# Order of a head pair's state products and its 64 column products in the retention stage of a decoder layer

## What was changed

Within a pair, the three state products of chunks 1 to 3 are issued first and the eight 64 column products of chunks 0 to 3 after them. Before, each chunk's state product was followed by that chunk's two 64 column products. The number and the shapes of the products are the same. The flags that begin and end an accumulation move with them: only the first state product carries `start=True`, and the products of the last chunk carry `stop=True`.

```diff
                 bank = pret[p % 2]
+                for c in range(1, NC):
+                    ts = slice(c * P, (c + 1) * P)
+                    nc.tensor.matmul(bank[:, ts], state[:, c - 1, p, :], q_T[:, p, ts],
+                                     start=(c == 1), stop=False, skip_group_check=True)
                 for c in range(NC):
                     ts = slice(c * P, (c + 1) * P)
-                    if c:
-                        nc.tensor.matmul(bank[:, ts], state[:, c - 1, p, :], q_T[:, p, ts],
-                                         start=True, stop=False, skip_group_check=True)
                     for e in range(2):
                         rows = slice(e * HD, (e + 1) * HD)
                         h = 2 * p + e
                         last = nc.tensor.matmul(bank[rows, ts], v_tok[:, c, h * HD:(h + 1) * HD],
-                                                sc_T[:, h % 4, c, :], start=(c == 0), stop=True,
+                                                sc_T[:, h % 4, c, :], start=False, stop=(c == NC - 1),
                                                 skip_group_check=True)
                 last.then_inc(r_done, 1)
```

## The computation

```python
qkv = x @ wqkv.T                                   # 8 heads of 64
q, k = _xpos_rotary(q, k, s)
decay = jnp.where(nm >= 0, gamma ** nm, 0.0)       # nm = i - j
scores = jnp.einsum('bhid,bhjd->bhij', q, k) * decay
ret = jnp.einsum('bhij,bhjd->bhid', scores, v)
# norm of ret per head over tokens and features, gate mish(x @ wg.T), @ wo.T
```

## The kernel as it stood

| what | value |
| --- | --- |
| median of 3 runs (lowest to highest) | 1539.82 us (1539.76 to 1541.76) |
| the profiled execution: its span | 1540.0 us |
| TensorE matmuls busy (PE) | 1479.0 us, 96% |
| TensorE weight loads busy (PEld) | 1174.3 us, 76% |
| VectorE busy (DVE) | 820.7 us, 53% |
| ScalarE busy (ACT) | 393.8 us, 26% |
| GpSimd busy (POOL) | 236.5 us, 15% |
| chain that ended last: "issue" | 49% |

### One profiled run, no edit

The page is one execution under the profiler, slowest core; times in us unless marked ns, Lnnn a source line. Parts: engine busy times, 40 slices in busy tenths (PEclk is TensorE's granted clock), DMA queues, the critical chain, the costliest instruction groups (busy, mean ns, idle before and its releaser), DMA issues.

```text
span 1540.0 us, 19760 instructions
## 1 busy us (share of the span) xinstructions
PE 1479.0 (96%) x7376; PEld 1174.3 (76%) x7376; DVE 820.7 (53%) x1510; ACT 393.8 (26%) x676; POOL 236.5 (15%) x196
## 2 busy tenths in 40 slices
PE   6999999999999999766999999999999999999997
PEld 5778787878787878444878878878788787887885
DVE  4768687877777777968224224233242342432512
ACT  4313131314140404212312222222222222222221
POOL 4120202020203031426200101001010010010200
PEclk9999999999999999565999999999999999999999
DMA  6000202020202020839000101001010020020000
GB/s 231 28 1 1 82 0 82 0 82 0 82 0 82 0 77 16 221 95 210 30 1 9 57 0 65 0 0 65 0 34 30 0 65 0 0 65 0 27 1 27
DMA packets 40637, 67.95 MB, mean 44 GB/s; under 512 B 9184, under 2 KB 9312, under 8 KB 40448
## 3 DMA queue, kind: packets, MB, share of 16 engines
q1 hardware_dynamic: 40608, 67.56, 14.1%
HBM read 51.82 MB, written 15.73 MB: 44 GB/s over the span
## 4 chain that ended last, share of the span: by engine, by line
issue 49%; POOL 3%; DVE 2%; PE 1%; DMA 0%; ACT 0%; SPq 0%; POOLq 0%; DVEq 0%; ACTq 0%
POOL x2b L1330 2%; DVE w_new L232 1%; POOL ln_rs L1316 0%; PE pxa L1021 0%; DMA mask_s<-in_mask 0%; PE pxa L1049 0%; DVE x_tok L1256 0%; DVE x_tok L1241 0%; DVE bn6b L1246 0%; POOL wd_l L247 0%; DVE w_new L236 0%; PE pup L1000 0%; PE pup L1002 0%; PE pup L1001 0%; ACT wd_h L241 0%
## 5 line engine op out<-in xcount | busy, mean ns | idle before, releaser
L1171 DVE TENSOR_TENSOR hid_l<-hid,hid_h 128x512 fp32r<-128x512 f32 x128 | 94.9, 741 | 472.7 <-ACT hid_h L1132 472.4
L1131 ACT ACTIVATE hid<-pup,bup_s 128x512 f32<-128x512 f32 x128 | 88.4, 691 | 548.4 <-PE pup L1002 548.4
L1000 PE MATMUL pdn<-wd_h,hid_h 128*128 128x512 f32 x512 | 209.3, 409 | 0.0
L1000 PE MATMUL pup<-x_h,w_h 128*128 128x512 f32 x512 | 202.8, 396 | 0.0
L1001 PE MATMUL pup<-x_h,w_l 128*128 128x512 f32 x512 | 202.4, 395 | 0.0
L1002 PE MATMUL pdn<-wd_l,hid_h 128*128 128x512 f32 x512 | 202.3, 395 | 0.0
L1002 PE MATMUL pup<-x_l,w_h 128*128 128x512 f32 x512 | 202.2, 395 | 0.0
L1001 PE MATMUL pdn<-wd_h,hid_l 128*128 128x512 f32 x512 | 202.2, 395 | 0.0
L1000 PEld LDWEIGHTS pdn<-wd_h,hid_h 128*128 128x128 f32 x512 | 96.1, 188 | 30.1 <-issue 10.4
L387 PE MATMUL acc<-w_h,x_h 128*128 128x512 f32 x256 | 104.7, 409 | 14.1 <-POOL x_l L847 10.8
L738 DVE RECIPROCAL sc_T<-sc_T 128x512 f32<-128x512 f32 x32 | 107.1, 3347 | 16.0 <-ACT sc_T L625 16.0
(11 more groups left out here) (158 smaller groups left out, 2524.0 us busy)
## 6 DMA issues: line engine op xcount, KB each, us to landing
x_tok<-in_x SPq DMA_DIRECT2D x8, 1024.0 KB, 5.4
out<-z_out SPq DMA_DIRECT2D x30, 256.0 KB, 2.1
x_raw<-in_xT SPq DMA_DIRECT2D x7, 1024.0 KB, 7.1
x_scratch<-x_tok SPq DMA_DIRECT2D x7, 1024.0 KB, 4.4
x_tok<-x_scratch SPq DMA_DIRECT2D x7, 1024.0 KB, 5.6
x_raw<-in_qup SPq DMA_DIRECT2D x16, 256.0 KB, 4.9
qk_tok<-in_sup SPq DMA_DIRECT2D x32, 128.0 KB, 5.0
x2b<-in_qdn SPq DMA_DIRECT2D x16, 256.0 KB, 4.8
```

The source lines that it names most:

```text
L1000: nc.tensor.matmul(dst, lh, rh, start=first, stop=False)
L1131: nc.scalar.activation(hid[:, f % 2, :], pup[f % 2][:, :], ACT.Relu, bias=bup_s[:, f:f + 1])
L1171: return nc.vector.tensor_tensor(dst, a, hi.bitcast(F32), ALU.subtract)
```

## Measured

Faster: a run takes 1.8% less time than it did.

The changed kernel takes 1512.62 us in the median (1512.18 to 1513.68, four runs) against 1540.79 us: a ratio of 0.9818 with a 95% interval of 0.9804 to 0.9832, or 28 us less. The forecast was 1515 us, between 1508 and 1524.

A forecast was written before the change was run, and what follows sets the result against it. TensorE was taken to bound the retention stage. Saving 0.86 us in each of 28 pairs gives 24 us, plus 1 us in the eighth sequence: 25 us off 1540, so 1515 us, between 1508 and 1524.

The forecast's parts named there:

- TensorE bounds the retention stage: In the retention stage over two sequences, TensorE is the bound: busy 99.80 of 99.80 us, with VectorE at 74.45.
- A pair falls from 2.73 to 1.87 us: Per pair, seven product segments become a state segment of 0.79 us and a 64 column segment of 1.08: 0.86 us less.
- 64 column passes stay as cheap in a row of sixteen as in the scores: In a pair's 64 column segment, each further pass costs about 0.060 us, taken from the scores' sixteen passes in 1.16 us.
- The entry may gain 0.1 us: At a pair's start, a full-width load now follows full-width work, which may gain another 0.1 us.
- The eighth sequence gives 1 us: In the eighth sequence TensorE has idle time, so only 1 us of gain was counted there.
- VectorE can follow: VectorE's wait for the head statistics, 13.6 us in five waits, shrinks by under 1 us a pair; nothing taken off.
- The way to a slower end: Products into the same bank half wait for one another: 6.55 us a pair, kernel 1646 us; chance of slower 0.03.

## Afterwards

### Why the prediction was right

The cause of the 28 us, shown by the runs: inside a head pair TensorE pays about 0.17 us each time the shape of its products changes, here between products of 128 rows by 128 columns and of 128 rows by 64 columns. In the trace the next weight load then begins only with its own matmul, after 0.17 us idle, instead of under the matmul before. Whether the price is this load itself or the wait until the running matmuls have ended, no run separates. Grouping the products took five of six such changes out of each pair, 0.86 us, and one at its entry, which gave only 0.07 us. With the old order and the state products cut to 64 columns, so that no change of shape is left inside a pair, the kernel took 1511.24 us: the gain without the reordering. With the new accumulation flags in the old order it took 1540.92 us, no gain. The Trainium skill says in "TensorEngine Tiling (Array Packing)", Key Properties, that changing the tiling mode, not just the tile, drains TensorE. The runs agree that such a change costs time and add the price: inside a pair 0.17 us for a change of columns and 0.15 us for a change of rows, at a granted clock of 1.00.

Point by point:

- **TensorE bounds the retention stage.** Right: it was busy for 99.80 of 99.80 us before and for 96.40 of 96.40 us after. What a pair lost, the stage lost.
- **A pair falls from 2.73 to 1.87 us.** Right to the hundredth, but that was luck: two errors cancelled. A further pass of a state product was put at 0.093 us; in kernels with other groupings four of them span 0.69 us and two 0.49 or 0.47, so it is about 0.11. A further 64 column pass was put at 0.060 us; eight span 0.66 and four 0.44, which gives 0.055. The 0.093 came from two groups with different entries: the run of eight passes followed full-width work, so its first load was hidden and its first two passes span only 0.38 us, while the two passes that it was compared with, 0.49 us, paid for a switch.
- **64 column passes stay as cheap in a row of sixteen as in the scores.** Right, on a condition that the prediction didn't name. The scores use half the rows and these products half the columns, and the price was carried over without a reason. It holds because the two heads alternate: issued head by head instead, the same sixteen passes took 1.51 us instead of 1.03 and the kernel 1528.47 us. The same section of the Trainium skill's "TensorEngine Tiling (Array Packing)", Key Properties, says that different tiles can load weights and multiply in parallel. These times agree with it.
- **The entry may gain 0.1 us**, the first state product's load being hidden. This was left out of the sum; it gained 0.07 (from the head statistics to the first product 0.21 us before, 0.14 after). With it a sequence of four pairs lost 77.93 - 74.16 = 3.77 us, and seven sequences 26.4 us, where the sum had 24. This is the larger part of the 3 us by which the forecast was short. The rest is smaller than what the start of the first pair varies by: 75.38 us in the profiled execution of before, 74.31 in that of after.
- **The eighth sequence gives 1 us.** It gave nothing: from its first pair to the first product of the feed-forward network it took 732.5 - 616.69 = 115.8 us before and 705.0 - 589.25 = 115.8 us after. There TensorE waits for VectorE, which unpacks weights, and the wait grew instead. The second pair of this sequence shows it: from its first product to the next other product TensorE took 630.62 - 625.94 = 4.68 us before and 601.99 - 598.50 = 3.49 us after, but the next pair began 11.33 us after this one in both (637.27 and 609.83). The granted clock in these two stretches was 0.50, the lower of its two levels (1.2 of 2.4 GHz), and TensorE had been waiting for VectorE just ahead of them; so a pair is longer there than 2.73 us. The waits of TensorE from 72 to 690 us, first before, then after (total us, times, longest):

```profile
PE acc L219 <- DVE qk_tok L236: 8.2, 5, 2.2
...
PE pas L505 <- DVE mv L709: 1.4, 1, 1.4
```

```profile
PE acc L219 <- DVE qk_tok L236: 12.9, 6, 3.5
...
PE pas L508 <- DVE mv L712: 2.7, 1, 2.7
```

- **VectorE can follow.** Right: in a pair amid a sequence its wait for the head statistics fell from 1.60 to 0.67 us and didn't vanish. By this, as an estimate, some 0.7 us more off TensorE in each pair would make VectorE the bound.
- **The way to a slower end**, in which products wait for the one before them in the same half of the bank and each pass takes 0.36 us, didn't happen: the sixteen passes took 1.03 us. A small part of it is real. With the heads one after the other, so that eight products in a row go into the same half, a pass took 1.51 / 16 = 0.094 us instead of 0.064.

### What to carry to other kernels

Look in the timeline for TensorE's weight loads that begin together with their own matmul, often marked with idle time before them that ends on "issue". Where this stands at each change of rows or columns, group the products by shape or cut the wide ones so that all have one shape. For an estimate, count the changes and multiply by the 0.17 us that such a row shows. Then check that the engine is the bound there: the same saving was worth everything in seven sequences and nothing in the eighth. When grouping half-width products, keep the halves alternating.

### What the runs showed of the hardware that was not expected

A change in the number of rows costs nearly as much as one in the number of columns, 0.15 against 0.17 us: with state products of 64 by 64 among products of 128 by 64 the load waited 0.17 us each time, although each state product used a quarter of the array, and the kernel, at 1534.97 us, was only 0.4% faster than before. And more, narrower products can be free: with the state products cut to 64 columns, the 14 products of a pair took 1.68 us (166.60 - 164.92), against 1.87 for the 11 products of two shapes in the changed kernel. Two alternating 64 column passes took 0.11 us together, as long as one pass of 128 columns, and a switch fell away.
